# A first pass over the maxima at an even pace, with two buffers of keys and the groups of heads written out

### What does this kernel compute?

```python
x = x + attention_layer(layernorm(x))   # x is 1 x 2048 x 128
x = x + moe(layernorm(x))
...
# attention_layer: 16 heads of 8, causal, fp32
q = q * cos + _rotate_half(q) * sin
k = k * cos + _rotate_half(k) * sin
scores = jnp.einsum('bhqd,bhkd->bhqk', q, k) / math.sqrt(hd)
scores = jnp.where(causal[None, None], -jnp.inf, scores)
attn = jax.nn.softmax(scores, axis=-1)
attn_out = jnp.einsum('bhqk,bhkd->bhqd', attn, v)
...
# then projection, residual, layer norm and a GELU MLP (128 -> 512 -> 128)
# moe: 9 experts of width 352, the two best of each token, SiLU gates
```

### What does the change do?

The keys get a second buffer, by the parity of the group. The loop over the groups is written out: the four groups are one list of 160 steps, on all engines, and semaphores are waited for by constants. The maxima of the first block stand ahead of step 0; all others are spread over the steps by a pace worked out from the widths and from the steps at which each block's maxima are due. Beside each score product the next maximum product is chosen from the other row half, where its run of four has one. Buffers of queries go by the block's number in place of a table.

```diff
-QM = [0, 1, 0, 2]
...
+ORDER = [(0, 1, 2, 3)] * NG
+BLOCKS = [(g, s) for g in range(NG) for s in ORDER[g]]
+STEPS = [(g, s, b) for g, s in BLOCKS for b in range(SUP * (s + 1))]
 NE = len(STEPS)
-LAG = 3
-EARLY = LAG + 5
-def first_step(s):
-    return STEPS.index((s, 0))
-def spread(items, cost, places, room):
-    out = {p: [] for p in places}
-    whole, rooms = sum(cost(x) for x in items), sum(room(p) for p in places)
-    spent, given, k = 0, 0, 0
-    for item in items:
-        while (spent + cost(item) / 2) * rooms > (given + room(places[k])) * whole:
-            given += room(places[k])
-            k += 1
-        out[places[k]].append(item)
-        spent += cost(item)
-    return out
-def width(s, b):
+MAXIMA = [(g, s, i, c, h) for g, s in BLOCKS for c in range(s + 1) for i in range(SUP) for h in range(G)]
...
-UH = (2, 3, 0, 1)
-MAXIMA = [(s, i, c, h) for s in range(NS) for c in range(s + 1) for i in range(SUP) for h in UH]
...
+def cost(u):
+    _, s, i, c, _ = u
+    return reach(s, i, c) + P // 2
+def paced():
+    room = [width(p) + P for p in range(NE)]
+    first = [u for u in MAXIMA if u[:2] == BLOCKS[0]]
+    rest = MAXIMA[len(first):]
+    places = {-4: first}
+    spent, at, dues = 0, 0, []
+    for block in BLOCKS[1:]:
+        spent += sum(cost(u) for u in rest if u[:2] == block)
+        dues.append((starts(block) - (2 if len(dues) < NS - 1 else 3), spent))
+    done, k = 0, 0
+    while k < len(rest):
+        def rate(due):
+            return (due[1] - done) / sum(room[at:due[0]])
+        due = max((d for d in dues if d[0] > at), key=rate)
+        pace, left = rate(due), done
+        for p in range(at, due[0]):
+            left += pace * room[p]
+            while k < len(rest) and (done + cost(rest[k]) / 2 <= left or (p == due[0] - 1 and done < due[1])):
+                places.setdefault(p, []).append(rest[k])
+                done += cost(rest[k])
+                k += 1
+        at = due[0]
+    return places
...
-    maxima = spread([("U", u) for u in MAXIMA], lambda x: reach(*x[1][:3]) + P // 2,
-                    range(ready[0] + 2, e[NS - 1] - 1), lambda p: width(*STEPS[p % NE]) + P)
...
+        scores = [("S", (p, h)) for h in range(G)] if 0 <= p < NE else []
+        waiting = list(maxima.get(p, []))
+        items, last = [], None
+        def score():
+            nonlocal last
+            items.append(scores.pop(0))
+            last = half_of(items[-1][1][1])
+        def maximum():
+            nonlocal last
+            run = [u for u in waiting if u[:4] == waiting[0][:4]]
+            u = next((u for u in run if half_of(u[4]) != last), run[0])
+            waiting.remove(u)
+            items.append(("U", u))
+            last = half_of(u[4])
+        while scores or waiting:
+            if scores:
+                score()
+            if waiting:
+                maximum()
+            if (len(scores) == 2 or not scores) and 0 <= p - LAG < NE and ("X", (p - LAG,)) not in items:
+                items.append(("X", (p - LAG,)))
+        if not items and 0 <= p - LAG < NE:
+            items.append(("X", (p - LAG,)))
+        return items + sorted(after[p], key=lambda x: x[0] != "N") + closing[p]
...
-        kz = sba("kz", [P, 2, S], F32R)
+        kz = sba("kz", [P, 2, 2, S], F32R)
...
-            return qT[s % 2] if kind == "Q" else qmT[QM[s]]
+        def queries(kind, block):
+            j = BLOCKS.index(block)
+            return qT[j % 2] if kind == "Q" else qmT[j % 3]
...
-            pre = list(tally(PRE))
-            attention(pre, 0, lambda n, k, d=0: n[k] + d)
-            with pe.Fori(0, NG - 1) as g:
-                attention(tally(BODY), g, lambda n, k, d=0: g * BODY_N[k] + (PRE_N[k] + n[k] + d))
-            attention(tally(LAST), NG - 1, lambda n, k, d=0: (NG - 1) * BODY_N[k] + PRE_N[k] + n[k] + d)
+            attention()
```

More of the change, by code:

```diff
@@ L56, with starts, ends, width @@
 CWT = 2 * NI + 1
-STEPS = [(s, b) for s in range(NS) for b in range(SUP * (s + 1))]
-NE = len(STEPS)
-LAG = 3
-EARLY = LAG + 5
-def first_step(s):
-    return STEPS.index((s, 0))
-def spread(items, cost, places, room):
-    out = {p: [] for p in places}
-    whole, rooms = sum(cost(x) for x in items), sum(room(p) for p in places)
-    spent, given, k = 0, 0, 0
-    for item in items:
-        while (spent + cost(item) / 2) * rooms > (given + room(places[k])) * whole:
-            given += room(places[k])
-            k += 1
-        out[places[k]].append(item)
-        spent += cost(item)
-    return out
-def width(s, b):
+LAG = 3
+NB = 3
+ORDER = [(0, 1, 2, 3)] * NG
+BLOCKS = [(g, s) for g in range(NG) for s in ORDER[g]]
+STEPS = [(g, s, b) for g, s in BLOCKS for b in range(SUP * (s + 1))]
+NE = len(STEPS)
+MAXIMA = [(g, s, i, c, h) for g, s in BLOCKS for c in range(s + 1) for i in range(SUP) for h in range(G)]
+def starts(block):
+    return STEPS.index((*block, 0))
+def ends(block):
+    return starts(block) + SUP * (block[1] + 1) - 1
+def width(k):
+    _, s, b = STEPS[k]
     return W - max(b - SUP * s, 0) * P
@@ L89, in reach @@
     return W if c < s else (i + 1) * P
-UH = (2, 3, 0, 1)
-MAXIMA = [(s, i, c, h) for s in range(NS) for c in range(s + 1) for i in range(SUP) for h in UH]
-def schedule():
[L113 to L124, removed]
-    maxima = spread([("U", u) for u in MAXIMA], lambda x: reach(*x[1][:3]) + P // 2,
-                    range(ready[0] + 2, e[NS - 1] - 1), lambda p: width(*STEPS[p % NE]) + P)
[L128 to L139, removed]
-    closing = defaultdict(list)
[L141 to L166, removed]
@@ L169, with half_of, rows_of @@
[L169 to L181, removed]
+def half_of(h):
+    return h // 2
+def rows_of(h):
+    return slice(half_of(h) * HALF, (half_of(h) + 1) * HALF)
+def cost(u):
[24 more added lines that the diff above has]
+    return places
@@ new lines, in schedule, with put, turn, merged @@
+def schedule():
+    maxima = paced()
+    first_of, last_of, chunk_of, chunk_end = {}, {}, {}, {}
+    for p in sorted(maxima):
+        for g, s, i, c, h in maxima[p]:
+            first_of.setdefault((g, s), p)
+            chunk_of.setdefault((g, c), p)
+            last_of[g, s] = chunk_end[g, c] = p
+    value_end = {}
+    for k, (g, s, b) in enumerate(STEPS):
+        chunk_end[g, b // SUP] = max(chunk_end[g, b // SUP], k)
+        value_end[g, b // SUP] = k + LAG
+    after, where = defaultdict(list), {}
+    def put(p, kind, *args):
+        after[p].append((kind, args))
+    def turn(kind, block, low, high, want):
+        free = [p for p in range(low, high + 1) if p not in where.values()]
+        where[kind, block] = min(free, key=lambda p: (abs(p - want), p))
+        put(where[kind, block], kind, *block)
+    for j, block in enumerate(BLOCKS):
+        p = ends(block) + LAG
+        put(p, "F", *block)
+        turn("T", block, p + 1, p + 3 if j + 1 < len(BLOCKS) else p + 1, p + 2)
+        put(where["T", block] + 1, "N", *block)
+    for block in BLOCKS:
+        put(last_of[block], "M", *block)
+        turn("R", block, last_of[block] + 1, starts(block) - 1, last_of[block] + 2)
+    for j, (g, s) in enumerate(BLOCKS):
+        low = last_of[BLOCKS[j - 2]] if j >= 2 else -20
+        turn("Q", (g, s), low, first_of[g, s] - 1, first_of[g, s] - 2)
+    for g in range(NG):
+        for c in range(NS):
+            low = chunk_end[g - 2, c] + 1 if g >= 2 else -20
+            if g:
+                low = max(low, where["K", (g - 1, c)] + 3)
+            turn("K", (g, c), low, chunk_of[g, c] - 1, chunk_of[g, c] - 2)
+    for g in range(1, NG):
+        for c in range(NS):
+            put(where["K", (g - 1, c)] + 1, "k", g, c)
+            put(where["R", (g - 1, c)] + 1, "q", g, c)
+            put(value_end[g - 1, c], "v", g, c)
+            assert where["Q", (g, c)] > where["R", (g - 1, c)] + 1
+    out = []
+    closing = defaultdict(list)
+    last_block = (NG - 1, ORDER[-1][-1])
+    p = max(last_of.values()) + 2
+    for s in ORDER[-1]:
+        p = max(p, where["T", (NG - 1, s)] + 2)
+        while p in where.values():
+            p += 1
+        where["O", s] = p
+        closing[p].append(("O", (s,)))
+        closing[p + 1].append(("Y", (s,)))
+        p += 2
+    def merged(p):
+        scores = [("S", (p, h)) for h in range(G)] if 0 <= p < NE else []
[22 more added lines that the diff above has]
+        return items + sorted(after[p], key=lambda x: x[0] != "N") + closing[p]
+    low = min(list(maxima) + list(after))
+    return [x for p in range(low, max(closing) + 1) for x in merged(p)]
@@ L183, in tally @@
+FLAT = schedule()
+TURN = {x: n for n, x in enumerate(x for x in FLAT if x[0] in "KQRTO")}
+TOLD = {block: sum(1 for u in MAXIMA if BLOCKS.index(u[:2]) <= j) for j, block in enumerate(BLOCKS)}
+def tally():
     c = Counter()
-    for item in items:
-        c.update(events(item))
+    for item in FLAT:
+        c[item[0]] += 1
+        c["turn"] += item[0] in "KQRTO"
         yield item, c.copy()
```

(223 more changed lines are left out.)

87 lines of the change are left out of this document (2 added, 85 removed).

### Where does the old version spend its time?

How to read it: one execution, slowest core, us unless ns; L and a number is a source line. 1 busy time by engine, 2 the same in 40 slices (tenths; PEclk the granted TensorE clock), 3 DMA queues, 4 the chain that set the end, 5 groups by cost and what they waited for, 6 DMA issues and landing times.

```text
span 933.1 us, 16476 instructions
## 1 busy us (share of the span) xinstructions
PE 849.4 (91%) x4688; PEld 490.5 (53%) x4688; DVE 649.5 (70%) x1268; ACT 528.6 (57%) x1047; POOL 201.1 (22%) x292
## 2 busy tenths in 40 slices
PE   2569999999899999899999999878799999999997
PEld 1345554445444454444455444355577677676675
DVE  2988769377678288685678882156877777777776
ACT  2301557676566776567767667643355555555653
POOL 4362120101020102111011101186702212112112
PEclk9755589999999999999999999999599999999999
DMA  4000000000000000000000000032000000000001
GB/s 97 1 0 1 1 1 1 2 1 2 4 2 1 2 1 2 4 1 2 1 2 1 2 1 1 1 117 70 23 1 1 1 0 0 0 0 0 0 0 45
DMA packets 15052, 9.12 MB, mean 10 GB/s; under 512 B 4128, under 2 KB 14848, under 8 KB 14976
## 3 DMA queue, kind: packets, MB, share of 16 engines
q1 hardware_dynamic: 12768, 7.39, 2.9%
q10 hardware_dynamic: 2208, 0.80, 0.4%
HBM read 7.14 MB, written 1.05 MB: 9 GB/s over the span
## 4 chain that ended last, share of the span: by engine, by line
PE 78%; DVE 9%; issue 6%; ACT 4%; POOL 1%; DVEq 1%; DMA 1%; ACTq 0%; SPq 0%; POOLq 0%
PE ps L985 15%; PE ps L1038 12%; PE ps L1024 11%; PE ps L1152 8%; PE ps L1027 6%; PE ps L1121 5%; PE ps L1122 5%; PE ps L1123 5%; PE ps L1011 4%; DVE mpart L778 3%; ACT probs L622 2%; PE ps L1028 2%; PE ps L1142 2%; PE ps L1079 1%; DVE probs L744 1%
## 5 line engine op out<-in xcount | busy, mean ns | idle before, releaser
L778 DVE TENSOR_REDUCE mpart<-ps 128x1 f32<-128x512 f32 (+3 forms) x640 | 352.1, 605 | 94.4 <-PE ps L1029 49.7
L622 ACT ACTIVATE probs<-ps 128x512 f32<-128x512 f32 (+3 forms) x640 | 300.7, 537 | 158.5 <-PE ps L1038 157.7
L1038 PE MATMUL ps<-qmT,kz 64*128 64x512 f32 (+3 forms) x640 | 223.4, 428 | 15.8 <-issue 6.2
L1024 PE MATMUL ps<-kz,qT 64*128 64x512 f32 x384 | 163.8, 494 | 3.9 <-DVE mpart L778 2.1
L985 PE MATMUL ps<-probs,vg 128*32 128x512 f32 (+3 forms) x1280 | 154.6, 556 | 4.3 <-ACT oT L596 3.0
L1038 PEld LDWEIGHTS ps<-qmT,kz 64*128 64x128 f32 x640 | 106.5, 192 | 86.9 <-ACT probs L622 65.9
L483 POOL TENSOR_SCALAR_AFFINE_SELECT probs<-probs 128x512 f32<-128x512 f32 x64 | 40.6, 635 | 358.5 <-ACT probs L622 358.5
L1024 PEld LDWEIGHTS ps<-kz,qT 64*128 64x128 f32 x384 | 70.4, 199 | 83.5 <-DVE mpart L778 75.4
L915 DVE TENSOR_TENSOR h_lo<-hexp,h_hi 128x512 fp32r<-128x512 f32 (+1 forms) x108 | 89.0, 827 | 27.3 <-ACT h_hi L651 27.3
L663 ACT ACTIVATE gate<-ps 128x512 f32<-128x512 f32 (+1 forms) x108 | 63.8, 594 | 63.5 <-PE ps L1123 62.7
L932 DVE TENSOR_TENSOR hexp<-gate,ps 128x512 f32<-128x512 f32 (+1 forms) x108 | 74.2, 687 | 35.2 <-PE ps L1123 20.7
(11 more groups left out here) (143 smaller groups left out, 946.5 us busy)
## 6 DMA issues: line engine op xcount, KB each, us to landing
wgu<-in_L_ffn_Wg SPq DMA_DIRECT2D x9, 176.0 KB, 2.3
wgu<-in_L_ffn_Wu SPq DMA_DIRECT2D x9, 176.0 KB, 2.5
wdn<-in_L_ffn_Wd SPq DMA_DIRECT2D x9, 128.0 KB, 2.5
x_in<-in_L_attn_x SPq DMA_DIRECT2D x4, 256.0 KB, 4.8
out<-attn SPq DMA_DIRECT2D x4, 256.0 KB, 2.5
w_sb<-in_L_attn_W ACTq DMA_DIRECT2D x2, 256.0 KB, 5.4
wdn<-in_L_ffn_Wd SPq DMA_DIRECT2D x9, 48.0 KB, 2.6
wqkv_sb<-in_L_attn_Wqkv ACTq DMA_DIRECT2D x1, 192.0 KB, 4.1
```

Source lines behind the costliest of these rows:

```text
L622: act.activation(probs[k % NPS][:, h, off:W], sT[BANK[k * G + h]][:, 0:W - off], ACT.Exp, scale=SCALE).then_inc(exp_done, 1)
L778: v.tensor_reduce(out=mpart[s % 2][:, i, h, c:c + 1], in_=smax[BANK[MAXIMA.index(args)]][:, 0:width], axis=AX, op=ALU.max).then_inc(mx_fre ...
L1024: pe.matmul(bank, q, kz[rows_of(h), h % 2, c * W:(c + 1) * W], start=True, stop=True).then_inc(mx_full, 1)
L1038: pe.matmul(sT[BANK[k]][:, 0:W - off], kz[rows_of(h), h % 2, b * P:(b + 1) * P], qmT[QM[s]][rows_of(h), off:W], start=True, stop=True).the ...
```

### How fast was the old version?

| | |
|---|---|
| time, median of 3 runs | 958.6 us (935.38 to 974.55) |
| the profiled execution | 934.86 us, span 933.1 us |
| TensorE (PE) busy | 849.4 us, 91% |
| VectorE (DVE) busy | 649.5 us, 70% |
| ScalarE (ACT) busy | 528.6 us, 57% |
| reductions to maxima (L778) | 640, 352.1 us, 605 ns each |
| first U / first S / last S product starts | 58.8 / 93.8 / 604.5 us |

### What was predicted before the run?

The prediction took TensorE, busy for 91% of the span, to bound the attention stage. Loop edges 9 us, spread of the maxima 10 us and start 6 us summed to 25 us less: 934 us, range 905 to 955 us.

### What happened to the run time?

Faster: a run takes 4.3% less time than it did.

The kernel after took 894.44 us in the median of four runs (892.63 to 896.4). The kernel before, measured along with it, took 946.99 us (934.45 to 974.55). The ratio is 0.9568, with an interval of 0.9529 to 0.9606: 4.3% faster. It leaves out executions of the kernel before in which the TensorE clock stood at half for longer than in the others. The profiled execution spans 894.4 us against 933.1 us, 38.7 us less.

A forecast was written before the change was run, and what follows sets the result against it.

The forecast's parts named there:

- the loop's edges: Loop of groups on all engines: two edges go, each an issue gap of 3.06 us plus 1.3 us by clock; about 9 us.
- the spread of the maxima: Attention steps: with a second key buffer about 24 maxima a group move, each 0.15 us cheaper; 3.5 us a group, about 10 us.
- the start: First group: sixteen maxima instead of some fifty run ahead of the first scores, the rest sharing TensorE with scores; 6 us.
- The rival: First 22 steps: 144 packed maxima make TensorE wait for VectorE's banks, straight code stalls; about 965 us; slower by over 2%: 0.07.

### Why was the prediction off?

The prediction forecast 934 us, 25 us below its base of 958.6 us, from three terms: the loop's edges 9 us, the spread of the maxima 10 us, the start 6 us. The direction was right; the size was not, and the median came out at 894.44 us, below the range of 905 to 955. Of the 39.6 us between, 23.7 lie in the base, as the profiled execution that the terms were read from took 934.86 us; 13.5 lie in the gain, 38.5 us and not 25 between the profiled executions (934.86 and 896.4 us). In the gain the spread was sized too low, and the order of heads was put at nothing.

**The main cause.** The second buffer of keys lets the maxima lie beside the scores at an even pace, and this made the largest part of the gain. With the loop written out and the order of heads alternated, but one buffer and six empty steps a group, a full group took 122.5 us; with the even pace it took 113.8 us, both at full clock. That kernel's last step started at 583.8 us against 564.2 us after: 19.6 of the 38.3 us gained up to there. From the other side, the kernel after with only those six steps emptied took 932.55 us and not 894.44, a part of it by the clock.

**The edges of the loop, 9 us: right.** With the loop alone written out, the two stretches with an edge took 26.2 us each against 31.2 and 31.0 us, 9.8 us together.

**The spread of the maxima, 3.5 us a group: the step that failed.** The direction was right; both prices were off, and a group gained 8.7 us. The prediction said that 24 maxima a group move and that each is 0.15 us cheaper in its new place, from a price of 0.25 us in a crowded step and 0.1 us in an empty one. In the six steps, 21 maxima cost 1.1 us altogether (16.5 against 15.4 us in the kernel with loop and order changed), 0.05 us each. The other 34 steps took 97.3 us with 139 maxima, against 107.1 us with 160: 9.8 us for 21, or 0.47 us each. That is a whole product, 0.39 to 0.49 us in the rows. The 0.25 us had been taken from a full step of four scores and four maxima, and so was the price of a maximum that can have a partner and not of one too many. That the missing partner makes this price is argued and not shown: in the crowded group the weight loads of the maxima also waited 28.5 us for VectorE to free a bank, against 3.5 us after. With unread products beside the scores of the six empty steps, and nothing else unlike the kernel after, the group took 8.8 us more than after. Some 7 us of this, at full clock, are the pace itself (an estimate); the rest of the 8.7 us lies in what else the second buffer moves, as the transposes, which no run takes apart.

**What was not in the sum: the order of heads.** The prediction said that maxima would lie in the half that the scores leave free, and gave it no term. The kernel with loop and order changed together took 916.94 us in its profiled execution, 17.9 us less than the 934.86 us before; 9.8 us are the edges, and some 8 us are left for the order (an estimate). The order alone, on the kernel before, changed nothing that the whole time could show (0.9956, interval 0.9868 to 1.0045), but stretches at full clock gained, as steps 52 to 64 with 37.9 against 39.2 us. Undone in the kernel after it cost more, 37.4 to 39.9 us in the same steps, and 20 us in the one execution at the clock of the kernel after (912.63 against 892.63 us, both 0.940); the median was 927.42 us. That the order is worth more beside an even pace is what these stretches show; why is not shown.

**The clock.** The prediction priced it at the two edges alone. From within empty steps on the clock fell to 0.50 for 17 us in the first and 13.6 us in each of the next two groups of the kernel with the six steps emptied, and for 30 us in the kernel with only the loop written out, whose gain of 9.8 us vanished in the time (952.34 us). With unread products in those steps the falls of the second and third group were gone, that of the first was 10 us long, and the median was 923.12 against 932.55 us with them empty, though the intervals of the two ratios overlap. Empty steps did not always bring a fall: the profiled execution of the kernel before had none there, that of the kernel with loop and order changed had one in three groups, and the last steps, from 144 on, carry no maxima in any kernel and ran at full clock in all. Nor did a fall need them: with the old order of heads in the kernel after, the clock fell for 6.8 us in step 123, though every step from 0 to 140 carries maxima there. The kernel before ran from 934.78 us at a mean clock of 0.939 to 968.06 us at 0.888; the kernel after stayed within 892.63 and 896.4 us at 0.936 to 0.940. This is what made the base too high: 25 us were taken off a median of 958.6 us, of executions from 935.38 to 974.55 us.

**The start, 6 us.** The first scores started 20.6 us earlier, but step 40 came 1.9 us later, as the first steps carry up to 17 maxima each. By then the kernel after had done 234 maxima and the one before 216; at 0.47 us each these 18 are worth some 8 us (an estimate), paid back at the end, where steps 124 to 159 took 94.6 us against 105.6. By this estimate the term was of the right size, but it appears late. The rival, that this crowding would make the kernel slower, did not come about.

### What carries over to other kernels?

Where two streams of half-height products share TensorE, count partners as well as products: beside a score product one of the other stream cost 0.05 us here, and one in steps with more maxima than scores 0.47 us, so an even pace was worth a buffer. Look at the same time at the engine that frees the banks, which a crowded step makes TensorE wait for. Steps left thin can be paid a second time through the clock, in executions that a single profile may not show; compare kernels by profiles of like clock, stretch by stretch, and take the base of a forecast from the same execution as its terms. A part can have one size when it is added alone and another when it is undone in the whole (the order of heads here, some 8 and 20 us); measure both.

### What did the runs show of the hardware?

The granted clock fell while TensorE looked busy. In the kernel with the six steps emptied it was busy 6.35 of 7.20 us, at 1.00, just before 13.6 us at 0.55. In the kernel with the old order of heads it was busy 6.51 of 6.80 us before it fell. In the kernel before it was busy all of the time from 93.8 to 125 us and the clock stayed at 0.50. Products of 64 rows ran in each of these stretches, many without a partner in the other half. In the Trainium skill, "TensorE: Matmul & The Clock Gate", section "What's actually happening", throttled is the default state and activity releases it. The kernel with unread products in its six empty steps agrees, since with them the clock stayed at 1.00 where it had fallen without them; the kernel before does not, with TensorE busy for 31.2 of 31.2 us at 0.50.

The time at which the clock first rose behind the start varied by itself: near 100 us in the kernel with the six steps emptied and near 120 us in the kernel after, whose lists are alike up to step 21. So a gain or loss of some 10 us at the start in one profile tells nothing of the change.
